# Softmax division moved behind the value product, Pool takes the expert masks, and the set-up moves into the first block

**Trace summary.** One profiled execution on the slowest core, in us unless ns is written; L12 is line 12 of the kernel. 1 busy time (PEld: TensorE's weight loads), 2 busy tenths in 40 slices (PEclk: granted clock), 3 DMA queues, 4 the chain that ended last, 5 costly groups with the idle time before them and its releaser, 6 DMA issues. The chain is left out here.

```text
span 1350.9 us, 18639 instructions
## 1 busy us (share of the span) xinstructions
PE 1095.1 (81%) x5840; PEld 688.3 (51%) x5840; DVE 685.6 (51%) x2047; ACT 651.9 (48%) x2069; POOL 335.9 (25%) x280
## 2 busy tenths in 40 slices
PE   1667878877278878698899889899998879896996
PEld 0335454543144444586688445444445546685663
DVE  5347474755176676454353235545546614442554
ACT  1155555454277775533332345634536435543775
POOL 3032323224143333810100103231313330002210
PEclk7978887889578776898999989999999988997998
DMA  5203030201521010200000200000000000001001
GB/s 184 93 1 94 1 94 2 87 8 32 159 56 46 11 47 1 94 1 0 0 0 0 71 8 1 9 1 9 1 1 1 1 19 1 0 0 50 1 16 47
DMA packets 32600, 42.28 MB, mean 31 GB/s; under 512 B 2560, under 2 KB 27776, under 8 KB 32256
## 3 DMA queue, kind: packets, MB, share of 16 engines
q1 hardware_dynamic: 31664, 40.38, 9.5%
q10 hardware_dynamic: 848, 0.83, 0.3%
HBM read 20.23 MB, written 2.10 MB: 17 GB/s over the span
## 5 line engine op out<-in xcount | busy, mean ns | idle before, releaser
L450 POOL TENSOR_TENSOR p<-p,recip 128x512 f32<-128x512 f32 x192 | 203.0, 1058 | 553.4 <-DVE recip L479 553.4
L440 ACT ACTIVATE p<-masked,nmax 128x128 f32<-128x128 f32 x512 | 198.7, 390 | 218.2 <-DVE nmax L466 206.3
L491 DVE COPY pt<-pair 128x512 f32<-128x512 f32 x192 | 131.4, 684 | 175.6 <-PE pair L423 174.7
L423 PE MATMUL pair<-ident,p 128*128 128x128 f32 x768 | 138.5, 308 | 49.7 <-POOL p L450 49.4
L423 PEld LDWEIGHTS pair<-ident,p 128*128 128x128 f32 x768 | 93.9, 154 | 111.3 <-POOL p L450 70.6
L345 PE MATMUL pair<-xe,w_part 128*128 128x512 f32 x480 | 121.5, 406 | 15.3 <-DVE hid L1250 14.6
L345 PE MATMUL pair<-hid_part,w_part 128*128 128x512 f32 x456 | 118.0, 399 | 10.9 <-DVE hid_part L1748 9.9
L440 ACT ACTIVATE p<-pair,nmax 128x128 f32<-128x128 f32 x256 | 90.8, 375 | 63.5 <-DVE nmax L472 60.1
L345 PEld LDWEIGHTS pair<-xe,w_part 128*128 128x128 f32 x480 | 94.3, 197 | 38.2 <-DVE hid L1250 17.1
L345 PEld LDWEIGHTS pair<-hid_part,w_part 128*128 128x128 f32 x456 | 87.9, 194 | 31.8 <-ACT hid_part L1719 9.5
L411 PE MATMUL pair<-pt,val 128*32 128x128 f32 (+1 forms) x1536 | 96.2, 303 | 2.5 <-DVE pt L491 2.5
(11 more groups left out here) (198 smaller groups left out, 1799.0 us busy)
## 6 DMA issues: line engine op xcount, KB each, us to landing
weights_b<-parts SPq DMA_DIRECT2D x36, 128.0 KB
stack<-parts SPq DMA_DIRECT2D x36, 128.0 KB
q_stack<-parts SPq DMA_DIRECT2D x24, 128.0 KB
k_stack<-parts SPq DMA_DIRECT2D x24, 128.0 KB
weights_a<-parts SPq DMA_DIRECT2D x24, 128.0 KB
context<-in_ctx SPq DMA_DIRECT2D x8, 256.0 KB, 3.5
weights_a<-in_w SPq DMA_DIRECT2D x2, 1024.0 KB, 7.1
out_x<-x_t SPq DMA_DIRECT2D x4, 512.0 KB, 3.1
```

What stands on the lines that cost most here:

```text
L423: mm = eng.transpose(t_pair[:, m % 2, h * SEQ:(h + 1) * SEQ], self.p[:, m % 3, h, :], ident[:])
L440: e = eng.activation(self.p[:, n % 3, h, :], src, ACT.Exp, bias=self.nmax[:, n % 2, h:h + 1], scale=scale, accum_out=self.sums[:, n % 3, h ...
L450: eng.tensor_tensor(self.p[:, m % 3], self.p[:, m % 3], self.recip[:, m % 3].unsqueeze(2).to_broadcast([P, QUAD, SEQ]), ALU.mult)\
L491: eng.tensor_copy(self.pt[:, m % self.depth].rearrange("p h k -> p (h k)"), t_pair[:, m % 2, :]).then_inc(s["pt_ready"].sem, 1)
```

**Reference program.**

```python
def sdpa(q, k, v, causal):
    scale = 1.0 / np.sqrt(q.shape[-1])
    scores = jnp.einsum('bhqd,bhkd->bhqk', q * scale, k)
    if causal:
        scores = jnp.where(mask, scores, jnp.finfo(jnp.float32).min)
    p = jax.nn.softmax(scores.astype(jnp.float32), axis=-1).astype(q.dtype)
    return jnp.einsum('bhqk,bhkd->bhqd', p, v)
...
vm = expert_mask(token_type_ids)[..., None]
x = rms_norm(hidden_states, ln_in_w)
mixed = jnp.where(vm, x @ v_qkv, x @ l_qkv)
...
q, k = apply_rotary(q, k, position_ids, l)
ctx = sdpa(q, k, v, causal=True)
attn_out = jnp.where(vm, ctx @ v_dense, ctx @ l_dense)
hidden_states = residual + attn_out
ci = rms_norm(hidden_states, ln_post_cross_w)
cctx = sdpa(cq, ck, cv, causal=False)
hidden_states = hidden_states + cctx @ cdense_w
```

**Patch.** In self and cross attention (`late`), Pool no longer multiplies the weights: TensorE turns the undivided Exps. The reciprocals of a sequence's four quads are kept; Pool repeats each over the columns of its head (`widened`), TensorE turns that tile into PSUM beside the value products, and DVE multiplies the products by it after copying them to SBUF (`post`). In self attention Pool then applies the two expert masks (`by_expert`), which DVE did. The set-up block is gone: its work stands at the start of self attention's programs, with a semaphore for each load, the first norm by Ln and Exp instead of Sqrt and a reciprocal, and the rotary tables after the first masked inputs. ScalarE loads a table set with Ln and Exp ahead of self and media attention; the norm of the next group and the output projection move to slightly later places. Media attention still divides the weights. The core of the diff (the removed `set_up`, new buffers and signals left out):

```diff
-            self.recip = sb("recip", [P, 3, QUAD], F32, own)
+            if late:
+                self.recip = sb("recip", [P, 2, self.unit, QUAD], F32, own)
+                self.chunks, rows = late
+                self.wide = sb("wide", [P, 2, self.chunks, QUAD, self.unit // self.chunks, rows], F32, own)
+            else:
+                self.recip = sb("recip", [P, TURN + 1, QUAD], F32, own)
...
+                    if self.late and (m + 1) % self.unit == 0:
+                        self.wait(eng, "norm_ready", u + 1)
+                        for c in range(self.chunks):
+                            eng.matmul(self.divisors(u)[:, c, :], self.wide[:, u % 2, c].rearrange("p h q d -> p (h q d)"),
+                                       ident[:], start=True, stop=True, skip_group_check=True).then_inc(s["wide_out"].sem, 1)
...
-                    self.wait(eng, "norm_ready", m + 1)
+                    self.wait(eng, "p_ready" if self.late else "norm_ready", m + 1)
...
+        def divisors(self, u):
+
+            return bank[4 + u % 2][:, GT // 2:GT // 2 + self.chunks * SEQ].rearrange("p (c n) -> p c n", c=self.chunks)
+
+        def widened(self, eng, u):
+            self.wait(eng, "recip_ready", (u + 1) * self.unit)
+            if u >= 2:
+                self.wait(eng, "wide_out", (u - 1) * self.chunks)
+            _, _, h, q, d = self.wide[:, 0].shape
+            src = self.recip[:, u % 2].rearrange("p (c q) h -> p c h q", c=self.chunks)
+            for c in range(self.chunks):
+                ins = eng.tensor_copy(self.wide[:, u % 2, c], src[:, c].unsqueeze(3).to_broadcast([P, h, q, d]))
+            ins.then_inc(s["norm_ready"].sem, 1)
+
+        def pool(self, eng, between, after=None):
+            for n in range(self.quads + 1 if after is None else self.quads + VALUE):
                 m = n - 1
-                if m >= 0:
+                if self.late:
+                    if m >= 0 and m < self.quads and (m + 1) % self.unit == 0:
+                        self.widened(eng, m // self.unit)
+                    u = (n - VALUE) // self.unit
+                    if after and n >= VALUE and (n - VALUE + 1) % self.unit == 0:
+                        after(eng, u)
+                elif m >= 0:
                     self.wait(eng, "recip_ready", m + 1)
-                    eng.tensor_tensor(self.p[:, m % 3], self.p[:, m % 3],
-                                      self.recip[:, m % 3].unsqueeze(2).to_broadcast([P, QUAD, SEQ]), ALU.mult)\
+                    eng.tensor_tensor(self.p[:, m % (TURN + 1)], self.p[:, m % (TURN + 1)],
+                                      self.recip[:, m % (TURN + 1)].unsqueeze(2).to_broadcast([P, QUAD, SEQ]), ALU.mult)\
                        .then_inc(s["norm_ready"].sem, 1)
...
+                    if self.late:
+                        u, q = divmod(m, self.unit)
+                        if u >= 2 and q == 0:
+                            self.wait(eng, "norm_ready", u - 1)
+                        to = self.recip[:, u % 2, q]
+                    else:
+                        if m > TURN:
+                            self.wait(eng, "norm_ready", m - TURN)
+                        to = self.recip[:, m % (TURN + 1)]
+                    eng.reciprocal(to, self.sums[:, m % (TURN + 1)]).then_inc(s["recip_ready"].sem, 1)
...
                     self.wait(eng, "ctx_ready", m + 1)
+                    if self.late:
+                        self.wait(eng, "wide_out", (m + 1) // self.unit * self.chunks)
                     self.post(eng, m // self.unit)
...
             def post(eng, u):
+                if u >= 2:
+                    eng.wait_ge(s["mixed_ready"].sem, s["mixed_ready"].upto(0, u - 1))
+                src = bank[4 + u % 2][:, 0:FC * P].rearrange("p (c n) -> p c n", c=FC)
+                eng.tensor_copy(divided[:, u % 2], src).then_inc(s["val_taken"].sem, 1)
+                eng.wait_ge(s["val_taken"].sem, s["val_taken"].upto(0, u + 1))
+                eng.tensor_tensor(divided[:, u % 2], divided[:, u % 2], att.divisors(u), ALU.mult).then_inc(s["back_out"].sem, 1)
+
+            def by_expert(eng, u):
                 g, b = divmod(u, GROUP)
+                eng.wait_ge(s["back_out"].sem, s["back_out"].upto(0, u + 1))
                 if b == 0 and g:
                     eng.wait_ge(s["out_ready"].sem, s["out_ready"].upto(g - 1, FC))
-                src = bank[4 + u % 2][:, 0:FC * P].rearrange("p (c n) -> p c n", c=FC)
                 for e in range(2):
                     mask = expert[:, e, u * SEQ:(u + 1) * SEQ].unsqueeze(1).to_broadcast([P, FC, SEQ])
-                    ins = eng.tensor_tensor(mixed[:, e, :, b * SEQ:(b + 1) * SEQ], src, mask, ALU.mult)
-                ins.then_inc(s["back_out"].sem, 1)
+                    ins = eng.tensor_tensor(mixed[:, e, :, b * SEQ:(b + 1) * SEQ], divided[:, u % 2], mask, ALU.mult)
+                ins.then_inc(s["mixed_ready"].sem, 1)
...
-                            lambda q: q % 2 == 0, post, spread_head)
+                            lambda q: q % 2 == 0, post, spread_head, late=(FC, HD0))
...
             def pe_front(eng, g, at, slot):
                 if slot == 0:
-                    if at == 1:
-                        mean(eng, g)
-                    elif 6 <= at < 10:
+                    if 6 <= at < 10:
                         project(eng, g, (at - 6) // 2, (at - 6) % 2)
                     elif at in (12, 14):
                         values(eng, g, at - 12)
+                elif (at, slot) == (1, 2):
+                    mean(eng, g)
...
             def pe_back(eng, g, at, slot):
-                if at == 4 and slot > 0:
+                if at == 5 and slot > 0:
...
-                    elif at == 1:
+                    elif at == 2:
                         norm.inverse_root(eng, g)
...
+            def rope_looked_up(eng):
+                came(eng, "consts_in")
+                eng.wait_ge(s["setup_d"].sem, s["setup_d"].upto(0, 9))
+                eng.matmul(bank[0][:, 0:SEQ], consts[:, 0:P], onehot, start=True, stop=True)
+                eng.matmul(bank[0][:, SEQ:2 * SEQ], consts[:, P:2 * P], onehot, start=True,
+                           stop=True).then_inc(s["rope_ready"].sem, 1)
...
+                    eng.dma_start(tt_first, a["tt"][0:GT].partition_broadcast(P)).then_inc(s["tt_in"].sem, 16)
+                    eng.dma_start(consts, a["consts"]).then_inc(s["consts_in"].sem, 16)
+                    eng.dma_start(pos_i, a["pos"].partition_broadcast(P)).then_inc(s["consts_in"].sem, 16)
+                    load_weights(eng, 0)
+                    eng.dma_start(ident[:], a["ident"]).then_inc(s["ident_in"].sem, 16)
+                    eng.dma_start(tt_rest, a["tt"][GT:].partition_broadcast(P)).then_inc(s["tt_rest_in"].sem, 16)
+                    eng.dma_start(x_t[:, :, GT:], a["x"][:, :, GT:]).then_inc(s["x_rest"].sem, 16)
+                    load_weights(eng, 1)
...
-                    masked(eng, 0, 1)
-                    eng.memset(val[:], 0.0).then_inc(s["setup_p"].sem, 1)
-                    att.pool(eng, around(pool_front, None, lambda *step: None))
+                    step = chain(eng, s["setup_p"])
+                    step(eng.memset(mean_w[:], 1.0 / DIM))
+                    step(eng.memset(eps_cols[:, 0:1], EPS_RMS))
+                    step(eng.memset(eps_cols[:, 1:2], EPS_LN))
+                    step(eng.memset(val[:], 0.0))
+                    came(eng, "tt_rest_in")
+                    for ready in (s["xv_ready"], s["xl_ready"]):
+                        eng.wait_ge(ready.sem, ready.upto(0, 1))
+                    eng.wait_ge(s["setup_d"].sem, s["setup_d"].upto(0, 9))
+                    experts(eng, step, is_one, tt_rest, GROUP, BATCHES)
+                    att.pool(eng, around(pool_front, None, lambda *step: None), by_expert)
...
+                    came(eng, "gates_in")
+                    eng.activation(gates[:], raw_gates[:], ACT.Tanh).then_inc(s["setup_a"].sem, 1)
+                    eng.preload_act_table_set("natural_log_exp_and_others")
+                    came(eng, "x_first")
+                    norm.square(eng, 0)
+                    eng.wait_ge(s["setup_p"].sem, s["setup_p"].upto(0, 3))
+                    norm.inverse_root(eng, 0)
                     first_front(eng, act_front, start=AFTER_NORM)
...
+                    step = chain(eng, s["setup_d"])
+                    came(eng, "tt_in")
+                    experts(eng, step, is_one, tt_first, 0, GROUP)
+                    came(eng, "scales_in")
+                    norm.scaled(eng, 0)
+                    norm.there(eng, 0)
                     masked(eng, 0, 0)
+                    masked(eng, 0, 1)
+                    rope_angles(eng, step)
+                    take_rope(eng, step)
                     first_front(eng, dve_front, start=AFTER_NORM)
...
+                    eng.wait_ge(s["setup_p"].sem, s["setup_p"].upto(0, 3))
+                    norm.tensor(eng, 0)
```

(122 more changed lines are left out.)

47 lines of the change are left out of this document (27 added, 20 removed).

**Forecast.** No engine was full; the loop of scores, maximum, Exp, division and turning set the pace, beside TensorE's projections. Sum: 1351 - 12 - 27 - 10 - 3 + 5 = 1304 us, range 1276 to 1330.

**Effect.** The edit hardly moved the run time (+0.48%).

The changed kernel took 1353.61 us (median of 20, 1349.14 to 1356.81) against 1347.15 us (1342.1 to 1351.27): ratio 1.0048, 95% interval 1.0039 to 1.0057. It is slower by half a per cent. The profiled execution took 1355.0 us.

The account below looks back on a forecast made before the run.

Parts of the forecast that it names:

- The moved norm: Norms in self and cross attention: removed table loads, with the moved mean, counted at half of 20.5 us, -10 us.
- Pool's release, -27 us: Attention loop: division of weights on Pool leaves; 60% of TensorE's waits, 25.7 us self and 18.8 us cross, -27 us.
- ScalarE's Exps as the next limit: Self and cross attention loop: after Pool's division leaves, four Exps of 390 ns to a quad become the limit.
- 60% of a sum of waits: Share of TensorE's waits for Pool's division, 25.7 us in self and 18.8 us in cross attention, counted as gain: -27 us.
- The divisors, +5 us: TensorE: 48 added turns of wide divisors, 14.8 us at 308 ns; two thirds fall into idle time, +5 us.
- Set-up -12: Start: norm ahead of rotary tables, Ln/Exp for the reciprocal; masked inputs near 18 to 20 us, -12 us.
- table loads -10 and -3 us: Norms on ScalarE: preloaded Ln/Exp set removes two loads each; -10 us in self and cross, -3 us in media attention.
- The forecast of slower, late masks at the output projection: Pool's masks late at output projection, four-step chain behind each divisor stops TensorE at 32 batches: near 1360 us; slower 0.03.

**Why the prediction of 1304 us was wrong.**

The main cause of the outcome is where the change puts the next group's norm. With only the norm's places put back (mean on TensorE, Ln and Exp on ScalarE, one value copy, and the like in cross attention), the changed kernel took 1329.7 us, a ratio of 0.9883 (0.9860 to 0.9906) to the kernel before instead of 1.0048: these places cost 1.65%, about 22 us, and hide a gain of 1.2%. So a kernel forecast 47 us faster came out 6.5 us slower.

**The moved norm, counted as a help, was the loss.** The prediction took 10 us off for table loads "with the moved mean", and put no price on the later places. The traces show two stops at each norm (quads are counted from 0 in each group of sixteen). The steady one comes of the late Ln and Exp: on ScalarE they now stand behind another quad's Exps (quad 2's), while the scaling that needs them still stands ahead of quad 3's maxima on DVE. In one group of self attention DVE waits 1.77 us for them, and quad 3's Exp comes 4.73 us after quad 2's, against 2.83 us with the norm's places back. That step took 4.72 to 4.74 us in every group of every trace with the late norm, 8 us more over the four groups of self attention than with the norm's places back. In cross attention it takes 4.95 us, against 2.29 to 2.90 us with the norm's places back, of which the step before gives a part back (3.37 to 5.20 us against 5.31 to 6.46 us); and TensorE waits 7.0 us there for the scaled input of the next projections, 0.2 us before and nothing with the norm's places back.

The other stop is at the mean on TensorE, in self attention. Before, the mean waited only for the squares and ran beside a quad's Exps. Now it waits also for the value copy that frees its bank, which moved behind those Exps: in that group the squares were ready at 129.17 us and the copy at 131.03 us, and ScalarE then sits 4.39 us without an Exp. The page "PSUM — Partial Sum Buffer" of the Trainium skill says (Engine vs sequencer instructions) that matmuls start and complete in program order and that ScalarE's and DVE's queues are strict FIFO; the trace agrees, with the scores at 134.53 us right behind the mean of 131.08 us. What this stop costs goes with the clock: the step from quad 1 to quad 2 took 6.26 to 6.40 us in the changed kernel and 6.28 to 6.66 us before it. It is down to 4.16 us with the norm's places back only in the three groups in which the mean ran at the upper clock level (1.96 us); at the lower level (3.75 us) it was up to 6.66 us at the old places too. In the group above, the Exps of quads 1 to 3 lie 11.07 us apart instead of 7.00, of which 1.69 us is the mean's length at the lower level. Which of the norm's moves weighs most, that of the mean, of the value copy or of Ln and Exp, was not run apart, and no run shows whether the late place is what holds the mean at the lower level.

**Size.** In the profiled executions self attention took 264.0 us with the late norm and 250.6 us without, cross attention 171.4 and 156.1 us. Not all of the second difference is the norm's: with the norm's and the output projection's places back, the program of cross attention is the same as with the norm's alone, and it took 164.4 us, at a granted clock of 0.78 and not 0.87 of 2.4 GHz. The changed kernel had 0.77 there. So at like clock some 7 us of cross attention go with the norm's places, beside the 13.4 us of self attention; the other 8.3 us came with the clock of one execution. With the weights divided again on Pool, self attention took 264.8 us at all the late places and 248.6 us at the old ones, at a mean granted clock of 0.85 in both.

**Pool's release, -27 us, was worth next to nothing.** TensorE's 44.5 us of waits for Pool were real, but others ended nearly as late. With Pool gone, the waits for Exp, for maximum and for the copy of the turned quad rose from 3.4 to 39.4 us, and to 32.4 us with the norm's places back. From Exp to Exp in the last group of self attention, four free quads (no norm, projection or rotary step between them) took 7.2 us before (1.55, 2.13, 1.55, 1.93) and 6.9 us after (2.30, 1.56, 1.53, 1.54): ScalarE's four Exps hold a quad at 1.54 us, and the two-pass evacuation holds every fourth at 2.2 to 2.3 us on DVE. In cross attention at the lower clock level a free quad took 2.17 us before and after, because TensorE's turns, scores and value products follow each other without a gap. From the timelines, quads late in cross attention, before and then after:

```profile
527.74 0.60 PE L397 MATMUL pair<-weights_b,stack 48*128 48x128 bf16 x4
...
529.90 0.60 PE L397 MATMUL pair<-weights_b,stack 48*128 48x128 bf16 x4
```

```profile
531.66 0.60 PE L411 MATMUL pair<-weights_b,stack 48*128 48x128 bf16 x4
...
533.83 0.60 PE L411 MATMUL pair<-weights_b,stack 48*128 48x128 bf16 x4
```

Putting the division of the weights back on Pool, with the old places, moved the time from 1333.5 to 1332.2 us, and at the late places from 1353.6 to 1350.9 us: the late division as a whole, its added divisors included, gained nothing. With no division at all, neither Pool's nor by turned divisors, the changed kernel had a ratio of 1.0011, against 1.0020 with Pool dividing the weights; the intervals overlap, so Pool's release by itself is worth at most a few us (that kernel still evacuates in two passes). The prediction had named ScalarE's Exps as the next limit, but took 60% of a sum of waits, where the time of a quad under that limit would have shown little to gain.

**The divisors, +5 us, were about right, in part by luck.** Without the turned divisors (and so without the division) the changed kernel took 1348.95 us, 0.37% less by the ratios, 5 us. But they kept TensorE busy for 21.1 us and not for the 14.8 us of the forecast, so three quarters and not two thirds fell into idle time.

**Set-up -12, table loads -10 and -3 us.** With only the joined set-up and the table set the kernel took 1332.2 us, ratio 0.9879 (0.9849 to 0.9909): 16 us for both, against 25 us forecast. The first Exp came 9.4 us sooner in the changed kernel (7.4 us in this one), against 12 forecast, and media attention took 3.4 us less. The loads in self attention gave little: self attention went from 251.0 to 248.6 us. Of each norm's two loads the first had been hidden, since ScalarE still waited for the mean behind it, 0.8 to 1.1 us. Cross attention went from 168.6 to 160.9 us, but at a granted clock of 0.83 instead of 0.74, so its share of the loads is open.

**The forecast of slower, late masks at the output projection, is a small part at most.** TensorE's wait for Pool's masks was 2.4 us by name, and three more waits ahead of that projection, 6.6 us, have no releaser in the trace; before, DVE's masking made it wait 6.8 us there. The masks do come late, and the output projection's later place hides it: with that projection put back alone, TensorE waited 16.4 us for the masks. In the whole that place cost nothing that was measured, for the kernel took 1355.0 us then. But not all of self attention's loss lies at the norm: from quad 3's to quad 8's Exp in the second group, around the output projection, it was 23.8 us before, 27.9 us after, 28.0 us with the norm's places back and 25.7 us with the output projection's place back as well.

**What to carry to other kernels.**

Where engines walk a pipeline in fixed orders, a block of work moved by a step can cost more than a whole pass taken off an engine gives: move a chain that crosses engines as one. Here Ln and Exp went behind another quad's Exps on ScalarE, while the scaling that needs them kept its place on DVE, ahead of the next quad's maxima. A sum of waits for one engine is a gain only as far as nothing else ends just as late, so look at the quads in which that engine is not last, and take the floor from the busiest engine there. When a change bundles several parts and the total barely moves, put them back one by one: here 16 us of gain and 22 us of loss lay under half a per cent.

**What the runs showed of the hardware.**

The granted clock of TensorE weighed as much as parts of the change did. One and the same program for cross attention took 164.4 us at 0.78 and 156.1 us at 0.87, in two kernels that differ only in where self attention's output projection stands. Over all these kernels the clock there was 0.71 to 0.87. The same four turns took 1.12 us at the lower level (1.2 GHz) and 0.66 us at the upper one; a free quad took 2.17 and 1.38 us.

A table load between Ln and Exp cost its 1.28 us and no more. In the timeline before, Ln ends at 141.59 us and Exp starts at 142.90 us:

```profile
140.90 0.69 ACT L273 ACTIVATE norm_dev<-pair,eps_cols 128x512 f32<-128x512 f32 x1 [1.09 <-PE pair L287]
141.61 1.28 ACT L275 ACT_TABLE_LOAD   x1
142.90 0.63 ACT L275 ACTIVATE norm_rstd<-norm_dev 128x512 f32<-128x512 f32 x1
```

The page "ScalarE: Activation LUTs" of the Trainium skill (What ACT_TABLE_LOAD costs) gives 1283 ns for the load and a further 1380 ns of drain; the load agrees, the drain isn't seen here, and the measurement decides.
